# Laying anew the order of three engines behind the embedding look-ups of a DLRM tower

**Trace summary.** The page is one execution under the profiler, slowest core; times in us unless marked ns, Lnnn a source line. Parts: engine busy times, 40 slices in busy tenths (PEclk is TensorE's granted clock), DMA queues, the critical chain, the costliest instruction groups (busy, mean ns, idle before and its releaser), DMA issues.

```text
span 109.4 us, 4004 instructions
## 1 busy us (share of the span) xinstructions
PE 101.2 (93%) x1710; PEld 87.3 (80%) x1710; DVE 79.8 (73%) x171; ACT 72.8 (67%) x190; POOL 68.3 (62%) x71
## 2 busy tenths in 40 slices
PE   4999999999999999879999999686899999999992
PEld 4678777888888787858899999485799999888980
DVE  4499999999999999996885865848528750683220
ACT  4499999799899999644781768308307578374231
POOL 2778777788777786877776777777777760000000
DMA  3999663654739951112221122111121211000000
GB/s 61 332 345 361 250 211 73 228 132 153 223 70 402 384 196 51 51 30 66 60 54 52 49 57 70 53 48 54 48 70 56 57 48 30 6 0 6 0 0 1
DMA packets 4679, 12.14 MB, mean 111 GB/s; under 512 B 1707, under 2 KB 1835, under 8 KB 4534
## 3 DMA queue, kind: packets, MB, share of 16 engines
q1 hardware_dynamic: 2594, 7.68, 20.8%
q0 software_dynamic: 2048, 4.20, 12.8%
q10 hardware_dynamic: 20, 0.02, 0.1%
HBM read 11.89 MB, written 0.00 MB: 109 GB/s over the span
## 4 chain that ended last, share of the span: by engine, by line
POOL 51%; PE 24%; issue 15%; DMA 5%; DVE 3%; ACT 1%; DVEq 0%
POOL gathered L257 51%; PE layers L356 9%; DMA gathered<-table,rows 3%; PE layers L351 3%; PE found L333 3%; DMA ids_sb<-ids_and_base 2%; PE found L504 2%; PE layers L382 2%; PE early L333 2%; DVE pairs L208 1%; PE early L356 1%; PE turned L309 1%; DVE pairs L215 1%; PE early L346 1%; PE layers L402 0%
## 5 line engine op out<-in xcount | busy, mean ns | idle before, releaser
L257 POOL DMA_INDIRECT gathered<-table,rows x64 | 67.5, 1055 | 20.8 <-issue 19.2
L516 DVE TENSOR_TENSOR onehot<-early,hot_rows 128x1536 fp32r<-128x1536 f32 (+1 forms) x22 | 34.4, 1603 | 1.5 <-PE early L266 1.5
L275 PE MATMUL found<-onehot,hot_high 128*128 128x512 f32 (+1 forms) x96 | 22.6, 372 | 0.3 <-ACT hot_high L611 0.2
L280 PE MATMUL found<-onehot,hot_low 128*128 128x512 f32 (+1 forms) x96 | 20.8, 359 | 0.6 <-DVE hot_low L530 0.6
L280 PEld LDWEIGHTS found<-onehot,hot_low 128*128 128x128 f32 x96 | 16.0, 188 | 3.8 <-DVE hot_low L530 1.0
L356 PE MATMUL layers<-pairs,w1p_sb 128*128 128x128 f32 x150 | 19.0, 276 | 0.0
L275 PEld LDWEIGHTS found<-onehot,hot_high 128*128 128x128 f32 x96 | 15.3, 188 | 3.8 <-DVE onehot L516 1.4
L611 ACT ACTIVATE pairs<-early 32x80 f32<-32x80 f32 (+2 forms) x56 | 12.1, 217 | 8.7 <-PE early L333 7.2
L356 PEld LDWEIGHTS layers<-pairs,w1p_sb 128*128 128x128 f32 x150 | 17.8, 192 | 0.0
L611 ACT ACTIVATE vecs<-turned 128x256 f32<-128x256 f32 (+2 forms) x19 | 8.3, 493 | 11.7 <-PE turned L309 9.8
L309 PE MATMUL turned<-ident,gathered 128*128 128x128 f32 x60 | 10.0, 281 | 2.6 <-DMA gathered<-table,rows 2.6
(11 more groups left out here) (65 smaller groups left out, 99.8 us busy)
## 6 DMA issues: line engine op xcount, KB each, us to landing
hot_sb<-hot_table SPq DMA_DIRECT2D x10, 512.0 KB, 3.8
w1p_sb<-w_pairs SPq DMA_DIRECT2D x1, 1280.0 KB, 7.1
gathered<-table,rows POOLq DMA_INDIRECT x64, 3.0
w_sb<-w SPq DMA_DIRECT2D x1, 512.0 KB, 7.5
dense_sb<-dense_t SPq DMA_DIRECT2D x1, 256.0 KB, 4.1
w1d_sb<-w_dense SPq DMA_DIRECT2D x1, 256.0 KB, 4.2
ids_sb<-ids_and_base SPq DMA_DIRECT2D x1, 64.0 KB, 1.9
hot_ids_sb<-hot_ids ACTq DMA_DIRECT2D x1, 20.0 KB
```

Source lines behind the costliest of these rows:

```text
L257: nc.gpsimd.indirect_dma_start(gathered[:, c, :], None, table, bass.IndirectOffsetOnAxis(rows[:, c:c + 1].bitcast(u32), 0),).then_inc(land ...
L275: nc.tensor.matmul(found[:, f % 2, first:first + n], hot_high[:, f % 2, k, :], onehot[:, f % 2, k, first:first + n], start=k == 0, stop=False)
L280: last = nc.tensor.matmul(found[:, f % 2, first:first + n], hot_low[:, f % 2, k, :], onehot[:, f % 2, k, first:first + n], start=False, st ...
L516: nc.vector.tensor_tensor(onehot[:, f % 2, k:k + n, first:first + n_samples], early[:, f % 2, first:first + n_samples].unsqueeze(1).to_bro ...
```

**Starting point.**

| what | before |
|---|---|
| time, median of 3 runs | 111.4 us |
| the profiled execution: its time, its span | 111.23 us, 109.4 us |
| TensorE busy | 101.2 us (93%) |
| VectorE busy | 79.8 us (73%) |
| ScalarE busy | 72.8 us (67%) |
| GpSimd busy | 68.3 us (62%) |
| granted TensorE clock, all stretches | 1.00 |
| TensorE busy in 70 to 80 us | 7.66 of 10.00 us |

**Reference program.**

```python
e = jnp.stack([tbl_0[ids[:, 0]], ..., tbl_25[ids[:, 25]]], axis=1)   # (512, 26, 128)
T = jnp.concatenate([r_dense[:, None, :], e], axis=1)                # (512, 27, 128)
Z = jnp.einsum('bnd,bmd->bnm', T, T)
z = Z[:, iu0, iu1]                            # upper triangle without diagonal: (512, 351)
h = jnp.concatenate([z, r_dense], axis=1)     # (512, 479)
h = jnp.maximum(h @ W_top1 + b_top1, 0.0)     # 512 wide
h = jnp.maximum(h @ W_top2 + b_top2, 0.0)     # 256 wide
y = h @ W_top3                                # (512, 1)
```

**Modification.** The three programs behind the look-ups are laid in another order. Groups 8, 9, 12 and 15 are copied out by VectorE and the rest by ScalarE (before: 5, 7, 9, 10, 11, 12 and 15 by VectorE). Each of the four parts of a first layer now raises its semaphore itself, so that the parts of a pair can come in any order. On TensorE turn 7 moves ahead of the second half's dot products, turns 10 to 14 and the dot products of halves 5 to 7 stand behind other pieces of first layers, some dot products are no longer split in two, and the three layers of tile 2 are complete before the last turn. The last tile's pieces are in a new order too. No computation is added or left out.

```diff
@@ -41,12 +41,12 @@
 H1, H2 = 512, 256
 N1, N2 = H1 // P, H2 // P
 BANK = 512
-SCALAR_GROUPS = (0, 1, 2, 3, 4, 6, 8, 13, 14)
+VECTOR_GROUPS = (8, 9, 12, 15)
 WARM = (8, 10)
 
 
 def emptied_by_scalar(groups):
-    return sum(g in SCALAR_GROUPS for g in range(groups))
+    return sum(g not in VECTOR_GROUPS for g in range(groups))
 
 
 def program(nc, table, ids_and_base, dense_t, hot_table, hot_ids, w1_pairs, w1_dense, b1, w2, b2, w3, y):
@@ -373,10 +373,7 @@
                     dense_part(t, i)
                 lifted(2 * t + 2)
                 last = pairs_part(t, i, range(SLOTS))
-                if i == 1:
-                    last.then_inc(h1_first, 1)
-                if i == 3:
-                    last.then_inc(h1_second, 1)
+                last.then_inc(h1_first if i < 2 else h1_second, 1)
 
             def second_part(t, o, i):
                 return nc.tensor.matmul(h2_ps[t][o], w2_sb[:, i, o * P:(o + 1) * P], h1_sb[:, i, :],
@@ -432,70 +429,70 @@
             pe.wait_ge(found_out, NH)
             dot_products(0)
             rest(NH - 2)
+            turn(7)
             pe.wait_ge(onehot_dve, 2 * NH + 2)
             dot_products(1)
-            rest(NH - 1)
             pe.wait_ge(rest_out, 1)
             dot_products(2, 0, PER // 2)
-            turn(7)
+            rest(NH - 1)
+            dot_products(2, PER // 2, PER // 2)
             pe.wait_ge(w1_in, 16)
-            first_layer(0, 2)
-            dot_products(2, PER // 2, PER // 2)
-            turn(8)
+            first_layer(0, 0)
             first_layer(0, 3)
-            turn(9)
             pe.wait_ge(rest_out, 2)
             dot_products(3, 0, PER // 2)
-            first_layer(0, 0)
+            turn(8)
+            first_layer(0, 2)
+            turn(9)
+            dot_products(3, PER // 2, PER // 2)
             first_layer(0, 1)
-            dot_products(3, PER // 2, PER // 2)
-            turn(10)
+            dot_products(4, 0, PER // 2)
             pe.wait_ge(w2_in, 16)
             second_layer(0)
-            dot_products(4, 0, PER // 2)
+            dot_products(4, PER // 2, PER // 2)
+            first_layer(1, 0)
+            turn(10)
+            first_layer(1, 1)
             turn(11)
-            first_layer(1, 0)
-            dot_products(4, PER // 2, PER // 2)
-            first_layer(1, 1)
-            turn(12)
-            dot_products(5, 0, PER // 2)
             first_layer(1, 2)
             first_layer(1, 3)
-            dot_products(5, PER // 2, PER // 2)
-            turn(13)
-            second_layer(1)
-            dot_products(6, 0, PER // 2)
             pe.wait_ge(small_in, 48)
             third_layer(0)
+            dot_products(5)
+            turn(12)
+            second_layer(1)
+            first_layer(2, 0)
+            first_layer(2, 1)
+            turn(13)
+            first_layer(2, 3)
+            first_layer(2, 2)
+            dot_products(6, 0, PER // 2)
+            third_layer(1)
             dot_products(6, PER // 2, PER // 2)
-            first_layer(2, 2)
             turn(14)
-            first_layer(2, 0)
-            dense_part(LAST, 0)
-            dot_products(7, 0, PER // 2)
-            first_layer(2, 1)
-            first_layer(2, 3)
+            second_layer(2)
+            dot_products(7)
+            third_layer(2)
             turn_last()
-            dot_products(7, PER // 2, PER // 2)
-            third_layer(1)
-            second_layer(2)
-            late_dot_products(0, PER // 2)
-            lifted(2 * TILES)
-            pairs_part(LAST, 0, range(EARLY))
-            third_layer(2)
-            dense_part(LAST, 2)
-            late_dot_products(PER // 2, PER // 2)
             pe.wait_ge(y_out, LAST)
             dense_part(LAST, 1)
             dense_part(LAST, 3, start=False)
+            late_dot_products(0, PER // 2)
+            dense_part(LAST, 0)
+            dense_part(LAST, 2)
+            late_dot_products(PER // 2, PER // 2)
+            lifted(2 * TILES)
             pairs_part(LAST, 1, range(EARLY))
-            pairs_part(LAST, 2, range(EARLY))
             pairs_part(LAST, 3, range(EARLY))
+            pairs_part(LAST, 0, range(EARLY))
             pe.wait_ge(late_dve, 1)
             pe.wait_ge(late_act, 1)
+            pairs_part(LAST, 1, range(EARLY, SLOTS)).then_inc(h1_last, 1)
+            pairs_part(LAST, 3, range(EARLY, SLOTS)).then_inc(h1_last, 1)
+            pairs_part(LAST, 2, range(EARLY))
+            pairs_part(LAST, 0, range(EARLY, SLOTS)).then_inc(h1_last, 1)
+            pairs_part(LAST, 2, range(EARLY, SLOTS)).then_inc(h1_last, 1)
             for i in (1, 3, 0, 2):
-                pairs_part(LAST, i, range(EARLY, SLOTS)).then_inc(h1_last, 1)
-            for i in (1, 0, 3, 2):
                 if i % 2 == 0:
                     pe.wait_ge(h1_act, LAST + 1 + i // 2)
                 else:
@@ -552,7 +549,7 @@
                 return nc.vector.tensor_scalar(h1_sb[:, i, :], h1_ps[t][i], b1_sb[:, i:i + 1], 0.0, ALU.add, ALU.max)
 
             def hidden(t):
-                dve.wait_ge(h1_second, t + 1)
+                dve.wait_ge(h1_second, 2 * t + 2)
                 rectify(t, 2)
                 rectify(t, 3).then_inc(h1_dve, 1)
 
@@ -574,30 +571,27 @@
             dve.wait_ge(dense_in, 16)
             copy(one_vector(DENSE, 0, B), dense_sb[:, :].rearrange("p (n r) -> p n r", r=RUN)).then_inc(dense_out, 1)
             compare(NH - 1, B // 2, B // 2)
-            vectors(5)
             products(0)
             keep_rest(NH - 2, 1)
             products(1)
-            vectors(7)
             keep_rest(NH - 1, 2)
             products(2)
-            vectors(9)
+            vectors(8)
             dve.wait_ge(small_in, 48)
             hidden(0)
+            vectors(9)
             products(3)
-            vectors(10)
-            vectors(11)
+            products(4)
             second_hidden(0, range(N2))
-            products(4)
-            vectors(12)
             hidden(1)
             products(5)
+            vectors(12)
             second_hidden(1, range(N2))
+            hidden(2)
             products(6)
-            hidden(2)
+            second_hidden(2, range(N2))
             late_vectors()
             products(7)
-            second_hidden(2, range(N2))
             dve.wait_ge(late_ready, 1)
             lift_late(copy, (0, 1)).then_inc(late_dve, 1)
             for i in (1, 3):
@@ -654,7 +648,7 @@
                 return nc.scalar.activation(h1_sb[:, i, :], h1_ps[t][i], ACT.Relu, bias=b1_sb[:, i:i + 1])
 
             def hidden(t):
-                act.wait_ge(h1_first, t + 1)
+                act.wait_ge(h1_first, 2 * t + 2)
                 rectify(t, 0)
                 rectify(t, 1).then_inc(h1_act, 1)
 
@@ -679,31 +673,33 @@
                     one_hot(f + 1, 0, B if f + 1 < NH - 1 else B // 2)
                 if f >= 1:
                     keep_found(f - 1, B if f < NH - 1 else B // 2)
-                if f >= 3 and f - 3 in SCALAR_GROUPS:
+                if f >= 3 and f - 3 not in VECTOR_GROUPS:
                     vectors(f - 3)
                 if f + 2 < NH:
                     distances(f + 2, early[:, f % 2, :])
             keep_found(NH - 1, B // 2)
             one_hot(NH - 1, B // 2, B // 2)
             products(0)
+            vectors(7)
             products(1)
-            vectors(8)
             products(2)
             act.wait_ge(small_in, 48)
             hidden(0)
             products(3)
             products(4)
+            vectors(10)
             hidden(1)
+            vectors(11)
+            result(0)
+            products(5)
             vectors(13)
-            products(5)
-            result(0)
+            hidden(2)
             vectors(14)
+            result(1)
             products(6)
-            hidden(2)
+            result(2)
             late_vectors()
             products(7)
-            result(1)
-            result(2)
             act.wait_ge(late_ready, 1)
             lift_late(copy, (2, 3)).then_inc(late_act, 1)
             for i in (0, 2):
```

**Forecast.** Behind the look-ups TensorE itself was taken as the bound. Gather waits -2.6, fewer splits -0.3, lift waits +0.5 and +0.7 gave -1.7 us, from 111.4 to 109.6 us, 8 times in 10 between 108.4 and 110.9.

**Outcome.** Run time went up by 0.99%.

The changed kernel takes 112.9 us (median of 14 runs, 111.48 to 115.05) against 111.41 us before: a ratio of 1.0099 with a 95% interval of 1.0062 to 1.0136. It is slower by about 1%, where 109.6 us was forecast.

What follows compares the result with a forecast made beforehand.

Steps and rivals of the forecast that it cites:

- the data waits: TensorE's waits for gathers, 2.6 us, mostly go; new waits for lifts of about 0.5 and 0.7 us appear.
- The sum: Whole kernel: -2.6 - 0.3 + 0.5 + 0.7 = -1.7 us, from 111.4 to 109.6 us.
- The waits for gathers: TensorE stood idle for gathered rows three times, 2.6 us in all; most of this was to go.
- The turns of groups 11 and 12: Delayed behind more first-layer work, TensorE reaches them at about 72.5 and 77.5 us, when their rows have landed.
- Fewer dot products split in two: On TensorE, fewer changes between kinds of matmul save perhaps 0.3 us, an estimate.
- the order of the last rectifications: Near the end, two tiles' parts finished early, then rectified under the remaining matmuls: a gain of no more than 0.2 us.
- A wait of about 0.5 us for a lift: Behind the fifth half's dot products, only a turn and a 1.95 us second layer cover ScalarE's 2.80 us lift.
- A wait of about 0.7 us behind the last half: TensorE waits about 0.7 us: some 2.2 us of work hides only part of a 2.58 us lift after a late copy.
- the two small savings: Fewer split dot products, perhaps 0.3 us, and the order of the last rectifications, no more than 0.2 us.
- The way named to the other side: Four or five waits of 0.5 to 0.7 us instead of two: about 112.6 us; slower by over 1% given 0.05.
- the last turn: TensorE turns the last four parts at 93.15 us, about 1.6 us after they landed, so its own order sets the end.

**Why the prediction was wrong.**

The prediction was 109.6 us; the kernel takes 112.9 us, 1% slower than before. Its reading of the data waits held in the main. What failed is the step that took TensorE's time for its work plus its waits for data: it left out that TensorE must be supplied with code, and what a hole in that supply does to its clock. The sum had no term for either; together they came to some 3.2 us.

**Main cause: the supply of TensorE's instructions.** TensorE's code comes in packets of 16 KB, 256 instructions, and the small dot products run through 64 matmuls and as many weight loads in 0.70 us, so through 256 instructions in 1.4 us. That is less than a packet needs: where TensorE had to wait for one, it went on 2.2 to 2.9 us after the packet was begun. The new order puts the last dot products and the late ones close together, in one block of 256 instructions and with a wait for VectorE's last copy between them. The packet for the block behind is begun 3.0 us into this block, 0.9 us after that wait has ended, and TensorE stops for 2.2 us in the middle of the late dot products, with an earlier hole of up to 0.65 us. That the wait holds the packet back is inferred from the times; that the supply of code is what fails is shown: three more warm-up transposes at the start, which move the code behind them by 6 instructions and change no order, took the kernel from 112.99 to 109.83 us in the same rounds, and the hole was gone; a delay of the same three transposes later on, with the place kept as it was but for two instructions, left it at 113.51 us.

**Second, from the first: the clock.** After the hole the granted clock fell from 1.00 to 0.50 in the changed kernel's first profile, for 6.8 us, and for 5.9 of them matmuls ran without a break. In its other executions the mean granted clock tells of the same: in most it fits 3.4 us at half clock, in some 6.8 us or none (an estimate from the means 0.985, 0.970 and 1.000). By the changed kernel's own executions the half clock costs 1.0 to 1.5 us (112.6 to 113.1 against 111.6 us) or some 3 us. So of the 3.2 us between 112.99 and 109.83 about 2 us are holes (111.62 against 109.68 us, both profiled with the clock at 1.00) and the rest is clock. The Trainium skill has these two levels too ("TensorE: Matmul & The Clock Gate", Part 1): half rate for an idle TensorE, full rate for a busy one. The trace agrees on the two levels and on the fall, with 0.50 in 2.2 us of idling, but a busy TensorE went on at 0.50 for those 5.9 us. With the three warm-up transposes added the clock stayed at 0.999 or higher in all four executions.

Point by point:

- The waits for gathers go, 2.6 us: right. No wait for a gather is listed after the change. The turns of groups 11 and 12, forecast for 72.5 and 77.5 us, come at 73.8 and 79.7 us.
- Fewer dot products split in two, 0.3 us saved, and the order of the last rectifications, at most 0.2 us: no run isolates either.
- A wait of about 0.5 us for a lift behind the dot products of half 5, where the first layer of tile 2 needs it: right in kind and size, 0.43 us.
- A wait of about 0.7 us behind the last half: too large. With the three warm-up transposes added, where no hole hides it, it is 0.17 us.
- The sum, -1.7 us to 109.6 us: the order with its code six instructions further on is worth -1.44 us (109.83 against 111.27 us). That is near the sum, in part by luck, as the last wait was put 0.5 us too long and the two small savings were not measured. The kernel before depends on its place or on such padding too: with 32 tiny matmuls in the look-ups it took 110.83 us, 0.4 us less. What the sum left out is the term of +3.2 us.
- The way named to the other side, four or five waits of 0.5 to 0.7 us for lifts and hidden layers: it named a time near the measured one, 112.6 us, for a reason that is not the one. Two such waits were found, of 0.43 and 0.23 us.
- That the last turn, made at 93.15 us before, came 1.6 us after its rows had landed was read as TensorE being the bound. It was, but a TensorE that is busy in every slice can still be close to its code supply. In the kernel before four blocks of 256 instructions ran for only 3.4 to 3.8 us each, and once the next packet was complete only 1.8 us before its block began, where a TensorE that had to wait went on 1.3 to 1.5 us after the packet was complete. The margin was thin and no row that the prediction used shows it.

**What to carry to other kernels.**

Where TensorE runs long stretches of very short instructions, compare their time for 256 instructions (1.4 us for these dot products) with that of an instruction packet (2.2 to 2.9 us), spread long matmuls between short ones, and look whether a wait in the block holds the next packet back. In a trace, a gap put down to "issue" inside a run without a wait is likely one of code supply if another, in the same trace or in that of a shifted kernel, lies a multiple of 256 instructions away and an instruction packet was begun two to three microseconds ahead of its end; all 13 such gaps in the eleven traces here had both. Before an order is judged by its time, move its code by a few harmless instructions at the start: the same order measured 112.99 and 109.83 us.

**What the runs showed of the hardware.**

- A shift of the code by 6 instructions was worth 3.2 us of 113. With 64 and 128 instructions of padding in the look-ups the large hole went and one of 1.4 us came at another block end, both times behind entry 1217 of the trace's list of TensorE and its queue.
- A block of code that TensorE had to wait for was used 2.2 to 2.9 us after its packet was begun, and 1.3 to 1.5 us after the packet was done.
- The hole of 2.2 us near the end was followed by the half clock for 6.8 us in one profiled execution and not at all in another (111.62 us); with three transposes late and three warm-ups fewer, a hole of 1.6 us was followed by 3.4 us of it. In the five variants whose largest hole was 0.9 us or less, no execution had a mean clock below 0.999. A hole of 1.4 us that ended at 59 us was followed by 3.4 us of half clock in one profiled execution, and not in another kernel's. The kernel before has no such hole in its profile, and yet one of its 13 executions beside the later experiments had a mean clock of 0.985 (113.19 us); nothing on record says why.
- The padding was not as cheap as dot products of the same shape. 32 dot products (64 matmuls in the trace) take 0.70 us, 0.02 us each; four tiny matmuls on the identity, all to the same place, took 0.37 us, 0.09 us each. In the look-ups 16 and 32 of them moved the first dot products from 49.3 to 50.4 and 51.0 us.
